# Expert outputs scaled and added into the residual rows in DRAM by accumulating indirect DMA

## The diff under test

Every dispatched row gets a tail of 16 bytes: its token's number, its two probabilities, and its first expert. Places that no token takes hold a number in 512 spare rows behind `xln`. In the experts, DVE computes each row's weight from the tail and multiplies the results by it, and POOL adds them to the rows of `xln` in DRAM by indirect DMAs that accumulate, four for each group of 512 rows; the adds of an expert's first group wait until all adds of the experts before it have landed. `eo`, `gslot` and `gweight` are gone. The last stage loads `xln` three batches ahead, takes statistics on DVE, scale and shift on POOL, normalises on ACT, and stores; it is unrolled.

```diff
 # router, DVE
-nc.vector.tensor_copy(sidx[:, :, :], rslot[:, :, :]).then_inc(sidx_ready, 1)
-nc.vector.tensor_scalar(gslot[...], rslot[...], float(SLOTS - 1), None, ALU.min)
-nc.vector.tensor_scalar(rkeep[...], rslot[...], float(SLOTS), None, ALU.is_lt).then_inc(r_step, 1)
-dve.wait_ge(r_step, n.at(RS, 12))
+nc.vector.tensor_copy(sidx[:, :, :], rslot[:, :, :])
+nc.vector.tensor_copy(tail(y16, U32)[:, :, 0], token_id[:, :])
 dve.wait_ge(rprob_ready, n.at(1, 1))
-nc.vector.tensor_tensor(gweight[...], rprob[...], rkeep[...], ALU.mult)
+nc.vector.tensor_copy(tail(y16, FP32)[:, :, 1:3], rprob[:, :, :])
+nc.vector.tensor_copy(tail(y16, FP32)[:, :, 3], topf[:, :, 0]).then_inc(sidx_ready, 1)
+nc.vector.tensor_scalar(token_id[:, :], token_id[:, :], float(N), None, ALU.add).then_inc(r_step, 1)
 # attention, SP, behind the first load of x
+sync.dma_start(xln[TOK:TOK + SPARE, :], g["x_rows"][0:SPARE, :]).then_inc(spare_in, 16)
 # experts, SP
 def load_rows(e, gr):
     wait(sp, tr_full[1], e.at(2, gr - 1))
+    wait(sp, w_ready, e.at(2, gr - 1))
+    wait(sp, place_ready, e.at(2, gr - 1))
-def store(e, gr):
-    sp.wait_ge(dn_drained, e.at(4, 2 * gr + 2))
-    sp.dma_start(eo[...], y[:, gr, :, :]).then_inc(y_out[gr], 16)
 # experts, POOL
+def places(e, gr):
+    pool.wait_ge(rows_in[gr], e.at(16, 16))
+    wait(pool, y_added[gr], e.at(16 * RT))
+    nc.gpsimd.tensor_copy(place[:, gr, :], tail(rows[:, gr, :, :], U32)[:, :, 0]).then_inc(place_ready, 1)
+def add(e, gr):
+    if gr == 0:
+        for i in range(2):
+            wait(pool, y_added[i], e.at(16 * RT))
+    pool.wait_ge(y_ready, e.at(2, gr + 1))
+    pool.wait_ge(place_ready, e.at(2, gr + 1))
+    for t in range(RT):
+        nc.gpsimd.indirect_dma_start(out=xln[:, :], out_offset=bass.IndirectOffsetOnAxis(ap=place[:, gr, t:t + 1], axis=0),
+                                     in_=y[:, gr, t, :], in_offset=None, bounds_check=TOK + SPARE - 1, oob_is_err=True,
+                                     compute_op=ALU.add).then_inc(y_added[gr], 16)
 # experts, DVE: weights(e, gr) runs first in each step: five operations of 128x4
 def down_evacuation(e, gr):
     for u in range(2):
         dve.wait_ge(dn_full, e.at(4, 2 * gr + u + 1))
-        wait(dve, y_out[gr], e.at(16))
+        wait(dve, y_added[gr], e.at(16 * RT))
         nc.vector.scalar_tensor_tensor(y[...], dn[u][...], 1.0 / WS, b2[...], ALU.mult, ALU.add).then_inc(dn_drained, 1)
+    dve.wait_ge(dn_drained, e.at(4, 2 * gr + 2))
+    dve.wait_ge(w_ready, e.at(2, gr + 1))
+    for t in range(RT):
+        last = nc.vector.tensor_scalar(y[:, gr, t, :], y[:, gr, t, :], weight[:, gr, t:t + 1], None, ALU.mult)
+    last.then_inc(y_ready, 1)
 # last stage: gathers, idx, wt and the weighted adds are gone; SP's order:
+for n in range(BUFS - 1):                    # BUFS = 4
+    load(n)
+for n in range(B):
+    if n >= 1:
+        store(n - 1)                         # waits for c_done of batch n - 1
+    if n + BUFS - 1 < B:
+        load(n + BUFS - 1)                   # waits until the store before it has landed
+store(B - 1)
 # last stage, ACT, in place of DVE's normalise
+nc.scalar.activation(res[:, b, t, :], res[:, b, t, :], ACT.Identity, bias=nmr[:, b, t:t + 1],
+                     scale=rstd[:, b, t:t + 1]).then_inc(c_done, 1)
```

More of the change, by code:

```diff
@@ L30 @@
 SLOTS = E * CAP
+TAIL = 8
+ROW = 2 * D + TAIL
+SPARE = N
 LN_EPS = 1e-5
@@ L190, in head_at, with tail @@
     return (n, k % H) if n.in_range() else None
+def tail(rows, dt):
+    return rows[:, :, 2 * D:ROW].bitcast(dt)
 def build(nc, x, Wqkv, bqkv, Wout, bout, Wgate, bgate, pos_bias,
@@ L207, in build @@
     m_dram = [dram(f"m_dram{i}", (H, N), F16) for i in range(2)]
-    xln = dram("xln", (TOK, D), FP32)
-    disp = dram("disp", (SLOTS, 2 * D), F16)
-    eo = dram("eo", (SLOTS, D), FP32)
+    xln = dram("xln", (TOK + SPARE, D), FP32)
+    disp = dram("disp", (SLOTS, ROW // 2), U32)
     outer = ExitStack()
@@ L217, in build @@
         ident = keep("ident", [P, P], F16)
-        gslot = keep("gslot", [P, TOK // P * 2], U32)
-        gweight = keep("gweight", [P, TOK // P * 2], FP32)
+        expert_id = keep("expert_id", [P, E], FP32)
         attention(nc, locals())
@@ L235, in sem @@
             return ctx.enter_context(nc.semaphore(name))
-        ident, gslot, gweight = g["ident"], g["gslot"], g["gweight"]
+        ident, expert_id = g["ident"], g["expert_id"]
         xln, disp, qk_dram = g["xln"], g["disp"], g["qk_dram"]
@@ L260, in attention @@
         br2 = sb("br2", [P, TILES, E], FP32)
-        expert_id = sb("expert_id", [P, E], FP32)
         expert_row = sb("expert_row", [P, TILES, E], FP32)
         taken = sb("taken", [P, E], FP32)
+        token_id = sb("token_id", [P, TILES], FP32)
         xin = sb("xin", [P, TILES, D], FP32)
@@ L292, in attention @@
         nmr = sb("nmr", [P, TILES], FP32)
-        y16 = sb("y16", [P, TILES, 2 * D], F16)
+        y16 = sb("y16", [P, TILES, ROW], F16)
         hid16 = sb("hid16", [P, 2, HT, N], F16)
@@ L306, in attention @@
         sidx = sb("sidx", [P, TILES, 2], U32)
-        rkeep = sb("rkeep", [P, TILES, 2], FP32)
         rdiff = sb("rdiff", [P, TILES], FP32)
@@ L342, in attention @@
         scattered, cleared = sem("scattered"), sem("cleared")
-        tables_in, mask_ready = sem("tables_in"), sem("mask_ready")
+        tables_in, mask_ready, spare_in = sem("tables_in"), sem("mask_ready"), sem("spare_in")
         def full(eng, n, stage, part, k):
@@ L405, in head @@
                     sync.dma_start(disp[rows, :].rearrange("(b p t) d -> p b (t d)", p=P, t=TILES),
-                                   y16[:, :, :].rearrange("p t d -> p (t d)").unsqueeze(1).to_broadcast([P, SLOTS // CLEARINGS // P // TILES, 2 * TILES * D])).then_inc(cleared, 16)
+                                   y16[:, :, :].rearrange("p t d -> p (t d)").bitcast(U32).unsqueeze(1).to_broadcast([P, SLOTS // CLEARINGS // P // TILES, TILES * ROW // 2])).then_inc(cleared, 16)
                 if h == 0 and n.shift(2).in_range() and not (n.i is None and n.c + 2 >= B):
@@ L473, in _ @@
             sp.wait_ge(y_stored, 16 * B)
+            sp.wait_ge(spare_in, 16)
         @block.tensor
@@ L934, in rank @@
                     wait(dve, scattered, n.at(128))
-                    nc.vector.tensor_copy(sidx[:, :, :], rslot[:, :, :]).then_inc(sidx_ready, 1)
-                    nc.vector.tensor_scalar(gslot[:, bass.ds(n.at(2 * TILES), 2 * TILES)], rslot[:, :, :].rearrange("q t k -> q (t k)"),
-                                            float(SLOTS - 1), None, ALU.min)
-                    nc.vector.tensor_scalar(rkeep[:, :, :], rslot[:, :, :], float(SLOTS), None, ALU.is_lt).then_inc(r_step, 1)
-                    dve.wait_ge(r_step, n.at(RS, 12))
+                    nc.vector.tensor_copy(sidx[:, :, :], rslot[:, :, :])
+                    nc.vector.tensor_copy(tail(y16, U32)[:, :, 0], token_id[:, :])
                     dve.wait_ge(rprob_ready, n.at(1, 1))
-                    nc.vector.tensor_tensor(gweight[:, bass.ds(n.at(2 * TILES), 2 * TILES)], rprob[:, :, :].rearrange("q t k -> q (t k)"),
-                                            rkeep[:, :, :].rearrange("q t k -> q (t k)"), ALU.mult)
+                    nc.vector.tensor_copy(tail(y16, FP32)[:, :, 1:3], rprob[:, :, :])
+                    nc.vector.tensor_copy(tail(y16, FP32)[:, :, 3], topf[:, :, 0]).then_inc(sidx_ready, 1)
+                    nc.vector.tensor_scalar(token_id[:, :], token_id[:, :], float(N), None, ALU.add).then_inc(r_step, 1)
             rprob_ready = sem("rprob_ready")
@@ L998, in rank @@
                             out=disp[:, :], out_offset=bass.IndirectOffsetOnAxis(ap=sidx[:, t, k:k + 1], axis=0),
-                            in_=y16[:, t, :], in_offset=None, bounds_check=SLOTS - 1, oob_is_err=False).then_inc(scattered, 16)
+                            in_=y16[:, t, :].bitcast(U32), in_offset=None, bounds_check=SLOTS - 1, oob_is_err=False).then_inc(scattered, 16)
             def gate(n, part):
@@ L1095, in _ @@
                 for e in range(E):
-                    nc.gpsimd.memset(a["expert_id"][:, e:e + 1], float(e))
+                    nc.gpsimd.memset(g["expert_id"][:, e:e + 1], float(e))
                     nc.gpsimd.memset(a["expert_row"][:, :, e:e + 1], float(e * CAP))
                 nc.gpsimd.memset(a["taken"][:, :], 0.0)
+                nc.gpsimd.iota(a["token_id"][:, :], pattern=[[P, TILES]], base=0, channel_multiplier=1, allow_small_or_imprecise_dtypes=True)
+                nc.gpsimd.iota(tail(zero_rows, U32)[:, :, 0], pattern=[[1, TILES]], base=TOK, channel_multiplier=TILES)
                 nc.gpsimd.memset(a["halfneg"][:, :], -0.5)
@@ L1143, in sem @@
             return ctx.enter_context(nc.semaphore(name))
-        ident, disp, eo = g["ident"], g["disp"], g["eo"]
+        ident, disp, xln, expert_id = g["ident"], g["disp"], g["xln"], g["expert_id"]
         w1s, w2s = sb("w1s", [P, CT, FF], FP32), sb("w2s", [P, HT, D], FP32)
@@ L1150, in experts @@
```

(133 more changed lines are left out.)

## What the kernel has to compute

```python
B, N, D, H = 16, 512, 256, 16               # 8192 tokens of 256 values
E, K, CAP, FF = 8, 2, 1024, 1024            # 8 experts, 1024 places each, 2 choices per token
x = layernorm(x + attention(x))             # softmax over 39 fixed offsets, gated, projected
logits = relu(x @ rw1 + rb1) @ rw2 + rb2
vals, ids = top_k(logits, K);  probs = softmax(vals)
pos = place of each choice in its expert, in the order of the tokens
keep = pos < CAP                            # later choices of a full expert are dropped
disp[ids, pos] = x * keep
eo = relu(disp @ ew1 + eb1) @ ew2 + eb2     # per expert
y  = sum over k of eo[ids, pos] * probs * keep
out = layernorm(x + y)
```

## Where the time went without the edit

| what | value |
|---|---|
| measured, three runs | 2248.5 us median (2248.34 to 2259.8) |
| the profiled execution's own time | 2248.23 us |
| its span in the trace | 2245.7 us |
| first expert load of `rows` starts | 1648.4 us |
| last store to `eo` starts | 2013.85 us |
| combining stage: first load of `xln` starts | 2017.22 us |
| PE busy from 1720 to 1960 us | 240 of 240 us |
| DVE busy from 100 to 1560 us | 1320 of 1460 us |
| POOL busy, whole span | 930.2 us (41%) |
| mean DMA over the span | 74 GB/s |

### One profiled run, no edit

The page is one execution under the profiler, slowest core; times in us unless marked ns, Lnnn a source line. Parts: engine busy times, 40 slices in busy tenths (PEclk is TensorE's granted clock), DMA queues, the critical chain, the costliest instruction groups (busy, mean ns, idle before and its releaser), DMA issues. The chain is left out here.

```text
span 2245.7 us, 53354 instructions
## 1 busy us (share of the span) xinstructions
PE 1498.5 (67%) x21152; PEld 901.0 (40%) x21152; DVE 1647.6 (73%) x3074; ACT 1299.4 (58%) x1672; POOL 930.2 (41%) x711
## 2 busy tenths in 40 slices
PE   0258778686787877878778678776449999980000
PEld 0134434444344443444444444443227676660000
DVE  4049899998999999999998999998434444424544
ACT  1237677686776867868678677677335656530000
POOL 1224454645546455564554645635210000007773
PEclk9965676786777867768677686767669999995555
DMA  7843221312213212132121320200042323215686
GB/s 111 180 116 123 58 58 49 77 48 55 58 42 69 58 42 58 39 73 57 38 50 35 67 58 24 59 12 21 12 133 76 113 76 112 85 43 151 159 144 130
DMA packets 151047, 166.76 MB, mean 74 GB/s; under 512 B 27551, under 2 KB 136111, under 8 KB 150656
## 3 DMA queue, kind: packets, MB, share of 16 engines
q1 hardware_dynamic: 138528, 140.07, 24.6%
q0 software_dynamic: 12288, 23.39, 5.4%
HBM read 100.82 MB, written 72.78 MB: 77 GB/s over the span
## 5 line engine op out<-in xcount | busy, mean ns | idle before, releaser
L379 POOL TENSOR_TENSOR p<-sc,p 128x1280 f16<-128x1280 f32 x128 | 338.2, 2642 | 480.8 <-ACT sc L687 480.8
L686 ACT ACTIVATE p<-sc 128x1280 f16<-128x1280 f32 x256 | 329.3, 1286 | 259.8 <-PE opv L528 185.1
L797 DVE TENSOR_TENSOR sc<-st,score_bias 128x512 f32<-128x512 f32 (+3 forms) x1024 | 427.8, 479 | 55.2 <-PE st L512 36.0
L687 ACT ACTIVATE sc<-sc 128x1280 f32<-128x1280 f32 x256 | 326.2, 1274 | 0.0
L512 PE MATMUL st<-qs,ks 49*128 49x512 f16 (+3 forms) x1024 | 268.2, 376 | 56.5 <-DVE sc L797 46.5
L379 DVE TENSOR_TENSOR p<-sc,p 128x1280 f16<-128x1280 f32 x128 | 217.2, 1697 | 11.0 <-ACT sc L687 10.9
L526 PE MATMUL opv<-vs,p 128*128 128x33 f16 x2560 | 169.6, 183 | 52.2 <-ACT ob L680 26.0
L497 PE MATMUL gp<-featT,wr 128*128 128x512 f16 x768 | 198.5, 414 | 1.6 <-ACT featT L701 1.1
L526 PEld LDWEIGHTS opv<-vs,p 128*128 128x128 f16 x2560 | 151.9, 100 | 91.2 <-issue 66.5
L997 POOL DMA_INDIRECT disp<-y,sidx x128 | 144.1, 1125 | 101.6 <-issue 66.4
L1255 PE MATMUL up<-rowsT,w 128*128 128x512 f16 x768 | 171.3, 384 | 8.8 <-DVE w L1332 5.4
(11 more groups left out here) (149 smaller groups left out, 3029.2 us busy)
## 6 DMA issues: line engine op xcount, KB each, us to landing
qk_dram<-qk SPq DMA_DIRECT2D x64, 256.0 KB, 2.4
qs<-qk_dram SPq DMA_DIRECT2D x96, 128.0 KB, 4.0
ks<-qk_dram SPq DMA_DIRECT2D x96, 128.0 KB, 6.3
xin<-in_L_attn_x SPq DMA_DIRECT2D x16, 512.0 KB, 3.9
disp<-y SPq DMA_DIRECT2D x8, 1024.0 KB, 11.0
xres<-in_L_attn_x SPq DMA_DIRECT2D x16, 512.0 KB, 4.0
xln<-y SPq DMA_DIRECT2D x16, 512.0 KB, 2.8
rows<-disp SPq DMA_DIRECT2D x16, 512.0 KB, 6.9
```

What stands on the lines that cost most here:

```text
L379: engine.tensor_tensor(p16[:, h % 2, 1, :], sc[:, h % 2, :], p16[:, h % 2, 0, :], ALU.subtract).then_inc(plo_pool if h in POOL_HEADS else ...
L686: nc.scalar.activation(p16[:, h % 2, 0, :], sc[:, h % 2, :], ACT.Exp)
L687: nc.scalar.activation(sc[:, h % 2, :], sc[:, h % 2, :], ACT.Exp).then_inc(exp_ready, 1)
L797: last = nc.vector.tensor_tensor(sc[:, h % 2, COL[j]:COL[j] + w], st[bank][:, at:at + w], score_bias[:, e, p, 0:w], ALU.add)
```

## Measured

Faster: a run takes 4.8% less time than it did.

The changed kernel takes 2146.91 us (median of ten runs, 2141.69 to 2151.24) against 2253.42 us for the kernel before in the same comparison (ten runs, 2246.43 to 2267.23): a ratio of 0.9522, 95% interval 0.95 to 0.9543, or about 107 us less. The span of its profiled execution is 2147.0 us, 98.7 us less than that of before.

A forecast was written before the change was run, and what follows sets the result against it. The prediction took PE to bound the experts and the gathers to pace the combining stage. From 2248.5 us it took 130 off the last stage, added 8 for the exposed end and 4 for copy and longer rows: about 2131 us, range 2106 to 2160.

The forecast's parts named there:

- The gathers set the pace of the last stage: Combining stage, 228.5 us: gather issues keep POOL busy 128.5 us; removing gathers and weighted adds saves 130 us.
- Sixteen batches at 5.3 us and 13 us at the ends, 98 us: Last stage: each load waits for the store before it; batches 85 us plus ends of about 13 us.
- The scalings and adds fit beside PE: Experts: four DVE scalings of about 0.41 us and four POOL adds per group of some 22 us, beside PE.
- The way to the other side: Experts: adds landing after some 30 us make groups wait, sixteen times 8 us or more; about 2260 us; slower 0.03.
- Ten microseconds exposed behind the last group in place of a store's 3.4, entered as eight: Experts' end: last group's scaling, issues and landing exposed, about 10 us in place of a 3.4 us store: +8.
- The price of an add, taken from a gather as 1.0 us: Experts: each accumulating add should cost POOL about 1.0 us, like a gather.
- Four microseconds for the spare rows' copy and the longer rows in attention: Set-up and attention: copying the spare rows and the longer rows add +4 us.

## Review

### Why the prediction was right, and where its terms were off

The main cause of the measured outcome is that the 128 indirect gathers are gone. Leaving out only them in the kernel before took its last stage from 228.5 to 114.2 us; leaving out their weighted additions too took it to 86.9 us, against 88.8 us in the changed kernel. The forecast of 2131 us, with 2106 to 2160 us around it, stands 16 us below the 2146.9 us that were measured.

The misses partly cancel. Against the terms of the forecast, the two profiles show 9.7 us more gained in the last stage (139.7 against 130), but 4.0 us more exposed behind the experts (12.0 against 8), 2.6 us in the experts (against nothing) and 22.4 us more in attention (26.4 against 4). That the total came this near is in part luck.

*The gathers set the pace of the last stage, and what is left without them and their additions is paced by loads and stores.* Right, and shown. POOL spent 128.5 us issuing the gathers. With the gathers alone left out, DVE with its additions is the pace, busy for 101.1 of 114.2 us; in the changed kernel no compute engine is busy for more than 33 of 88.8 us, and twelve of the 16 loads wait for a store to land. The new load order, the unrolled code and ACT's part in it saved nothing: 86.9 us without any of the three. Whether the gathers' issue or the landing of their rows was the limit, no run separates.

*Sixteen batches at 5.3 us and 13 us at the ends, 98 us.* The cycle was right, 5.4 to 5.7 us in the trace, and the sum too high: 88.8 us. Four loads start together at the stage's start and the last four stores follow each other without a load between, so only twelve loads wait for a store. From the first store's start to the sixteenth's it is 74.3 us (2069.4 to 2143.7), not 85; the ends took 14.5 us.

*The scalings and adds fit beside PE.* Right. From the first load of the experts to PE's end it is 367.3 us against 364.7. The way to the other side, adds that land after 30 us where a group lasts 22, did not occur: a single add lands in a median of 3.8 us, and with plain writes in place of accumulation the experts took 367.2 us. Accumulating does have its price on the DMA engines, a share of 0.42 in the experts against 0.29 with plain writes; PE does not feel it.

*Ten microseconds exposed behind the last group in place of a store's 3.4, entered as eight.* Ten less 3.4 is 6.6, so the sum was off by 1.4 us to begin with. The exposed end took 16.1 us in place of 4.1, 12.0 more. The price of an add, taken from a gather as 1.0 us, is one part: an accumulating issue takes 1.54 us with 0.30 us between, 7.1 us for the four, where four plain writes took 4.8 us. But with plain writes the exposed end was only 1.4 us shorter. The forecast also left out 1.5 us between the last scaling and the first issue, and POOL's DRAIN at the stage's end: 3.0 us with accumulating adds, 5.3 us with plain writes, and none of note before, when SP stored (its DRAIN took 7 ns).

*Four microseconds for the spare rows' copy and the longer rows in attention.* This is the term that was wrong, and not for a reason that it named. The two profiles differ by 26.4 us there. The longer rows alone changed nothing (ratio 1.001). What cost most of the time is an accident of the edit: it removes two buffers of 512 bytes per partition and puts one of 32 bytes ahead of attention's buffers, and so moves the buffers of keys and queries from multiples of 512 to addresses 32 bytes off a multiple of 64. The same 42.28 MB in 44360 packets then kept the DMA engines busy for 22.6% of a stretch of ten batches instead of 20.2%, and the keys landed in 8.0 us instead of 6.4. Putting 992 unused bytes back lowered the ratio to the kernel before, each measured in its own comparison, from 0.9522 to 0.9456, about 15 us; putting 32 unused bytes into the kernel before raised its time by 0.71%, about 16 us. With the addresses given back the changed kernel takes 2136.9 us, 6 us from the forecast, in a comparison in which the kernel before took 2259.5 us.

The rest of the 26.4 us is spread. At the old addresses the experts started at 1648.4, 1663.0, 1654.9, 1660.6 and 1658.2 us in five programs (mean 1657.0), at the shifted ones at 1674.8, 1677.1 and 1670.2 (mean 1674.0): the shift is worth about 17 us, and the profile of before was the lowest of its group. Whether the router's operations and the copy cost a few microseconds can't be seen within that spread.

How the shift lengthens attention is open. TensorE waits for the keys in each batch, but its total wait for them in ten batches is 79.9 us in the changed kernel and 79.0 us with the addresses given back. Which of the shifted transfers costs PE how much was not separated either. The cost is also not general: the last stage's buffer moved as well, from byte 17792 to 16800, and the stage takes 88.8 us at either.

The Trainium skill, "DMA: Bandwidth & Descriptors", section "How a descriptor splits into AXI transactions", says that a descriptor not starting on a 256-byte boundary has its first transaction begin at the boundary below, with unused bytes in it. The direction agrees with the 22.6% against 20.2%, since the keys' buffer lay on such a boundary (120832) and no longer does (119840), and with the last stage, whose buffer lies off one at both addresses. But the unused bytes are fetched ones, while the keys are written to the shifted buffer; no run here shows the transactions themselves, and only one offset, 32 bytes, was tried. Which alignment is enough stays open.

### What to carry to other kernels

Where a stage is paced by indirect gathers of many small rows, adding results into their destination from the producing stage can hide that work under an engine that is bound elsewhere; what remains exposed is the last group's issue and landing. Count in that end what the engine that starts the DMAs still does before the next stage may begin (here 3.0 us of POOL's DRAIN). After an edit that adds, moves or removes a buffer, look at the addresses of the buffers behind it and at the queue's busy share for equal bytes in stages that the edit did not touch. Compare such a stage over several programs before pricing it: this one varied by 15 us between programs with the same addresses.

### What the runs showed of the hardware

- Attention's SBUF buffers moved to 32 bytes off a multiple of 64 (keys and queries from multiples of 512): the same packets and bytes took 22.6% of the DMA engines' time instead of 20.2%, and 128 KB loads landed in 8.0 to 8.1 us instead of 6.4; 0.7% of this kernel, shown from both sides. A 512 KB load buffer moved from a multiple of 128 that is not one of 256 (17792) to 16800 showed nothing: 88.8 us for its stage at either.
- An accumulating indirect DMA of 128 rows of 1 KB takes POOL 1.54 us to issue (median 1.55 us over all 64), where the plain write of the same rows takes 0.98 us (median) and a gather 0.95 us (median); it lands in a median of 3.8 us, the plain write in 2.4. For the same 8.60 MB the queue of these DMAs took 13.6% of the DMA engines' time from 1600 us on with accumulation and 4.5% without.
- Behind the last indirect DMAs of a stage, POOL's DRAIN took 3.0 us with accumulating adds and 5.3 us with plain writes before the next stage could begin.
